# Causal mask of the transposed scores: a select on Pool over the exponentials in place of mask matmuls

## The chip, the cores and the metric

The kernel runs on one core of one Trainium2 chip. The metric is device time in microseconds for one launch. The engines are TensorE (PE in the profile, PEld its weight loads), VectorE (DVE), ScalarE (ACT), GpSimd (POOL, here called Pool) and SyncE (SP), which issues the DMAs. Each runs its own instruction stream, and they meet by semaphores.

## The reference

The input is 8 sequences of 512 tokens with 128 channels. Layer 1 is an attention of 16 heads with 8 channels each without a mask; layer 2 is an attention of the same size with a causal mask, and then a mixture of four small expert networks for each token. Both start with a normalization and add their result to a residual. Cut to the masked part:

```python
q = _rms(heads(wq), qn_w)
k = _rms(heads(wk), kn_w)
v = heads(wv)
scores = jnp.einsum('bhqd,bhkd->bhqk', q, k) * HD ** (-0.5)
causal = jnp.tril(jnp.ones((T, T), bool))
scores = jnp.where(causal[None, None], scores, -jnp.inf)
attn = jax.nn.softmax(scores, axis=-1)
ao = jnp.einsum('bhqk,bhkd->bhqd', attn, v).transpose(0, 2, 1, 3).reshape(B, T, C) @ wo.T
```

## The kernel before, in words

The whole network is kept on the chip, one sequence after the other. An attention runs in two passes over the scores. In the first pass (task "score", lines 1064 to 1080) TensorE computes for one head and one block of 128 queries the scores with the queries on the partitions, and VectorE takes the negated maximum of each row (L846). These maxima go into spare rows of the queries (L853, L855), which are transposed anew (task "max_rows", L1090). In the second pass (task "shifted", lines 1092 to 1107) TensorE computes the scores transposed, with 128 keys on the partitions and the queries along the free dimension, already shifted by the maxima; ScalarE takes the exponential from PSUM into the tile probs (L697). One step covers four heads (a group) and one block of 128 keys, in two halves of two heads each, which use the two PSUM buffers wide0 and wide1 in turn. The task "values" (lines 1109 to 1120) multiplies the exponentials of a step with the values and a column of ones (L1118) and sums up the four key blocks of a group in PSUM (pv). There are 4 groups with 4 key blocks, so 16 steps (STEPS) an attention, and values of a step is issued two steps later (LAG = 2). The ring of probs has 4 places (RING).

Masked are the diagonal blocks of layer 2 alone (layer is 1 in the code, which counts from 0); blocks before the diagonal are left out (c0 is the first query that a key block touches, so a step is 512, 384, 256 or 128 queries wide), and behind it nothing is masked. In the first pass a second matmul adds -1e30 to the diagonal block of the scores (L1079, an identity times the constant mask_qk), in the second pass likewise (L1106, mask_kq), once for each head. These are 4 masks a step at L1106, 64 a sequence, 512 in all.

The order of the work is one list of tasks, written out by hand, that every engine walks (walk) and of which each takes its own part: TensorE the matmuls, ScalarE the copies and exponentials, VectorE maxima, normalizations and sums, Pool small arithmetic. So the order of the instructions of each engine follows the list. The attention of layer 2 of one sequence (the masked half, 16 steps) runs beside the end of layer 1's attention and the preparation of the next sequence (the table BESIDE2 says at which half step which task stands); the attention of layer 1 of the next sequence runs beside the experts of the one before (BESIDE1). The slots are: one start, one second sequence, a loop over 6 sequences, and two halves at the end in which ever less is left to run beside: the last masked half runs alone. Scores of the coming attention are computed ahead, between the steps (TILES2, TILES1).

Pool's tasks around the change, in the order of the list: "stats" (the power of -1/2 of the variance, L577 and L593, which VectorE waits for in "apply", L772 and L775), "keep_y" (L601 to L606: waits for the output's store, then two copies), "parts_in_rows" (L615 to L617: three instructions that write the keys' parts into k_tok), "res1" (two additions, L577), and "project" of layer 2. In the masked half, stats 0 stands behind step 0, stats 1 behind step 1, keep_y behind step 2, stats 2 behind step 4, stats 3 behind step 5, parts_in_rows in step 6 and res1 behind it. Pool has no part in "shifted". SyncE loads the next sequence's x when res1 is done, and stores each result.

"values" waits on TensorE for the exponentials by the semaphores wide_free of the two buffers (function written), which ScalarE raises with each exponential, and in the first key block of a group also until pv has been read (ot_ready):

```python
written(now, ("shifted", layer, i, 0), ("shifted", layer, i, 1))
first, per = step_of(now, layer, i)
if kb == 0 and first > 0:
    pe.wait_ge(ot_ready, now.count(first // BLOCKS, per // BLOCKS))
```

## Time and profile before

| what | us |
| --- | --- |
| median of 3 runs | 1521.81 |
| lowest and highest of these | 1520.47 and 1533.33 |
| span of the profiled execution, first to last instruction | 1529.5 |

The profile comes from one execution, and the list of times gives no separate time for it; its span alone lies between the second and the third of the runs. Busy shares over the span are TensorE 80%, weight loads 40%, VectorE 66%, ScalarE 52% and Pool 12%. A masked half takes some 75 us and an unmasked one 97 to 105. Times in the timeline count from the span's first instruction. The duration of a matmul in the profile holds its latency through the array; the starts of two that follow each other tell what one costs in a row. In a timeline an instruction with x2 or more stands for several of one line that follow each other, with the time from the first's start to the last's end.

### The profile page before, as it was taken

Reading aid. Unit: us, or ns where it says so; the run is one execution under the profiler, and the core shown is the slowest. Engines: PE = TensorE matmul, PEld = TensorE weight load, DVE = VectorE, ACT = ScalarE, POOL = GpSimd, SP = SyncE. Lnnn points to the kernel's source line nnn. Section 1 sums busy time; section 2 is a strip of 40 time slices with the busy share of each in tenths; the row PEclk is TensorE's granted clock in tenths of the full one; section 3 lists DMA queues with packets and bytes.
Section 4 is the critical chain, followed back from the end, with each engine's and each line's share of the span. In section 5 each row is a group of like instructions: output and inputs, shape, how many; then the busy total and the mean of one; then the engine's idle time right before and its main releaser. Section 6 shows DMA issues by size and latency. Waiting matters only on the chain.

```text
span 1529.5 us, 24767 instructions
## 1 busy us (share of the span) xinstructions
PE 1221.3 (80%) x8370; PEld 612.5 (40%) x8370; DVE 1005.2 (66%) x2361; ACT 790.5 (52%) x916; POOL 189.4 (12%) x239
## 2 busy tenths in 40 slices
PE   1795689888787897878977887878978789878877
PEld 1333234433443434524444344434335244454544
DVE  1675878786487847786567865877467875754522
ACT  1274275546454683647545574546736476453252
POOL 8103001210030100210012100301002010110000
PEclk8599799989998999989999899989999899978688
DMA  2000000000000000000000000000000000000000
GB/s 67 8 1 8 0 1 1 9 0 1 9 1 8 1 1 9 8 1 1 1 9 8 1 1 9 8 1 1 1 9 1 1 1 1 8 1 1 7 1 7
DMA packets 12652, 8.19 MB, mean 5 GB/s; under 512 B 1129, under 2 KB 12526, under 8 KB 12526
## 3 DMA queue, kind: packets, MB, share of 16 engines
q1 hardware_dynamic: 12526, 6.50, 1.5%
q8 instruction: 81, 1.33, 0.4%
q14 instruction: 45, 0.37, 0.1%
HBM read 4.40 MB, written 2.10 MB: 4 GB/s over the span
## 4 chain that ended last, share of the span: by engine, by line
PE 41%; DVE 23%; issue 19%; ACT 8%; DVEq 6%; POOL 3%; POOLq 0%; DMA 0%; ACTq 0%
DVE neg_max L846 10%; PE score L1076 9%; PE pv L1118 7%; PE wide L1157 7%; DVEq L745 6%; PE wide L1103 5%; PE score L1169 4%; ACT probs L697 3%; PE turn L984 2%; ACT k_t L681 2%; PE wide L1060 1%; DVE x L947 1%; PE score L1079 1%; ACT room L719 1%; DVE bn L760 1%
## 5 line engine op out<-in xcount | busy, mean ns | idle before, releaser
L846 DVE TENSOR_REDUCE neg_max<-score 128x1 f32<-128x512 f32 (+3 forms) x1024 | 562.6, 586 | 239.4 <-PE score L1079 162.8
L697 ACT ACTIVATE probs<-wide 128x1024 f32<-128x1024 f32 (+3 forms) x512 | 430.9, 863 | 372.2 <-PE wide L1103 197.1
L1076 PE MATMUL score<-k_t,q_t 128*128 128x512 bf16 (+3 forms) x1024 | 369.1, 377 | 173.6 <-DVE neg_max L846 119.7
L1076 PEld LDWEIGHTS score<-k_t,q_t 128*128 128x128 bf16 x1024 | 100.8, 100 | 502.0 <-DVE neg_max L846 348.6
L1103 PE MATMUL wide<-q_t,k_t 128*128 128x512 bf16 (+3 forms) x1024 | 283.4, 349 | 15.4 <-ACT probs L697 6.4
L1118 PE MATMUL pv<-probs,v_one 128*32 128x512 f32 (+3 forms) x2048 | 241.8, 545 | 1.0 <-ACT probs L697 0.8
L1103 PEld LDWEIGHTS wide<-q_t,k_t 128*128 128x128 bf16 x1024 | 97.0, 100 | 97.4 <-ACT probs L697 29.1
L687 ACT ACTIVATE q_t<-turn 128x1024 bf16<-128x1024 bf16 x64 | 65.4, 1022 | 95.7 <-PE turn L1090 95.6
L1079 PE MATMUL score<-mask_qk,id_b 128*128 128x128 bf16 x512 | 113.1, 226 | 0.0
L1106 PE MATMUL wide<-mask_kq,id_b 128*128 128x128 bf16 x512 | 105.1, 226 | 0.0
L1157 PE MATMUL wide<-att_t,wt 128*128 128x512 f32 x144 | 76.0, 669 | 12.0 <-ACT k_t L681 6.8
L577 POOL TENSOR_TENSOR ms<-mv,eps 128x4 f32<-128x4 f32 x24 | 4.8, 199 | 634.2 <-DVE mv L763 634.2
L719 ACT ACTIVATE room<-wide 128x1024 f32<-128x1024 f32 x48 | 49.1, 1023 | 58.4 <-PE wide L1157 57.9
L947 DVE SCALAR_TENSOR_TENSOR x<-score,wts,x 128x96 f32<-128x96 f32 x128 | 40.7, 318 | 53.7 <-PE score L1169 45.2
L1118 PEld LDWEIGHTS pv<-probs,v_one 128*32 128x32 f32 x2048 | 41.3, 110 | 70.1 <-issue 62.1
L1169 PE MATMUL score<-wt,room 128*128 128x96 f32 x512 | 65.9, 290 | 3.4 <-ACT room L719 1.8
L1169 PEld LDWEIGHTS score<-wt,room 128*128 128x128 f32 x512 | 63.7, 205 | 6.7 <-DVE neg_max L846 3.6
L681 ACT ACTIVATE k_t<-wide 64x2048 bf16<-64x2048 bf16 x32 | 59.5, 1867 | 11.8 <-PE wide L1060 11.8
L615 POOL TENSOR_TENSOR k_tok<-rest,part 128x512 bf16<-128x512 f32 x16 | 18.4, 1152 | 379.5 <-DVE part L821 379.5
L1157 PE MATMUL wide<-room,wt 128*128 128x512 f32 x128 | 58.3, 598 | 5.8 <-ACT probs L697 3.8
L703 ACT ACTIVATE o_t<-pv 128x512 f32<-128x512 f32 x64 | 38.2, 597 | 42.3 <-PE pv L1118 42.1
L1079 PEld LDWEIGHTS score<-mask_qk,id_b 128*128 128x128 bf16 x512 | 51.6, 101 | 9.3 <-issue 5.6
(156 smaller groups left out, 1408.5 us busy)
## 6 DMA issues: line engine op xcount, KB each, us to landing
x<-in_L_attn_z_dram SPq DMA_DIRECT2D x8, 256.0 KB, 2.9
out_dram<-x SPq DMA_DIRECT2D x8, 256.0 KB, 2.3
room<-in_L_ffn_e_l_dram SPq DMA_DIRECT2D x2, 256.0 KB
room<-in_L_ffn_e_up_dram SPq DMA_DIRECT2D x2, 128.0 KB
room<-in_L_ffn_e_w_dram SPq DMA_DIRECT2D x2, 128.0 KB
room<-in_L_ffn_e_l_dram SPq DMA_DIRECT2D x2, 128.0 KB
room<-in_L_ffn_e_down_dram SPq DMA_DIRECT2D x2, 128.0 KB
room<-in_L_attn_w_qkv_dram SPq DMA_DIRECT2D x1, 192.0 KB
```

Of the source, the lines that this page charges most:

```text
L681: nc.scalar.activation(flat(k_t[layer][0:ROWS, 0, 4 * half:4 * half + 4, :]), flat(wide[buf][0:ROWS, :, :]).bitcast(BF16), ACT.Copy).then_ ...
L687: nc.scalar.activation(flat(q_t[layer][:, 2 * g:2 * g + 2, :]), turn[:, :].bitcast(BF16), ACT.Copy).then_inc(turn_free, 1)
L697: nc.scalar.activation(probs[:, i % RING, 2 * half:2 * half + 2, c0:], wide[buf][:, :, c0:], ACT.Exp).then_inc(wide_free[buf], 1)
L745: dve.drain()
L846: nc.vector.tensor_reduce(neg_max[:, layer, qb, h:h + 1], score[buf][:, 0:width], AX.X, ALU.max, negate=True).then_inc(score_free, 1)
L1076: ins = nc.tensor.matmul(score[buf][:, 0:width], q_t[layer][:, h // 2, P * qb:P * (qb + 1)], k_t[layer][:, h % 2, h // 2, 0:width], start= ...
L1079: ins = nc.tensor.matmul(score[buf][:, P * qb:width], id_b[:, :], mask_qk[:, :], start=False, stop=True)
L1103: ins = nc.tensor.matmul(wide[buf][:, k, c0:], k_t[layer][:, k, pair, P * kb:P * (kb + 1)], q_t[layer][:, pair, c0:], start=True, stop=not ...
L1106: ins = nc.tensor.matmul(wide[buf][:, k, c0:c0 + P], id_b[:, :], mask_kq[:, :], start=False, stop=True)
L1118: ins = nc.tensor.matmul(pv[32 * j:32 * j + 32, c0:], v_one[layer][:, kb, GROUP * g + j, :], probs[:, i % RING, j, c0:], start=(kb == 0), ...
L1157: ins = nc.tensor.matmul(wide[buf][:, a, :], wt[:, at + len(srcs) * a + k, :], moving, start=(k == 0), stop=(k == len(srcs) - 1))
L1169: ins = nc.tensor.matmul(score[buf][:, OUTC * e:OUTC * (e + 1)], hid[source][:, a, P * k:P * (k + 1)], wt[:, at + a, KEPT:], start=(a == 0 ...
```

## The change

The mask matmul L1106 is dropped, so the transposed scores above the diagonal stay in PSUM as they are and go through the exponential. A new task of Pool, behind the second exponential of each masked step, replaces those exponentials by zero in the diagonal blocks of the four heads. Values waits for it by a new semaphore, causal. The mask mask_qk of the first pass stays. The constant mask_kq goes, with the select and the cast that made it. In keep_y a drain is added. The diff, whole but for the context:

```diff
-        mask_kq = sb("mask_kq", [P, P], BF16)
...
+        causal = sem("causal")
...
-            nc.gpsimd.affine_select(out=mask_f[:, 1, :], in_=mask_f[:, 1, :], compare_op=ALU.is_ge, fill=MASKED,
-                                    base=0, pattern=[[1, P]], channel_multiplier=-1)
-
...
-            nc.gpsimd.tensor_copy(mask_qk[:, :], mask_f[:, 0, :])
-            nc.gpsimd.tensor_copy(mask_kq[:, :], mask_f[:, 1, :]).then_inc(consts, 1)
+            nc.gpsimd.tensor_copy(mask_qk[:, :], mask_f[:, 0, :]).then_inc(consts, 1)
...
                     add(credit[:, 3:4], eps[:, 0, 0:1], eps[:, 0, 0:1])
+                    pool.drain()
                     nc.gpsimd.tensor_copy(x1[:, :, :], x1_new[:, :, :])
...
+                elif name == "shifted" and args[0] == 1 and args[2] == 1:
+
+                    i = args[1]
+                    buf, _, _, used = wide_of(now)
+                    diagonal = probs[:, i % RING, :, P * (i % BLOCKS):P * (i % BLOCKS + 1)]
+                    pool.wait_ge(wide_free[buf], used)
+                    add(credit[:, 3:4], eps[:, 0, 0:1], eps[:, 0, 0:1])
+                    nc.gpsimd.affine_select(out=diagonal, in_=diagonal, compare_op=ALU.is_ge, fill=0.0,
+                                            base=0, pattern=[[0, GROUP], [1, P]], channel_multiplier=-1).then_inc(causal, 1)
+                    pool.drain()
...
-                                               q_t[layer][:, pair, c0:], start=True, stop=not layer)
-                        if layer:
-                            ins = nc.tensor.matmul(wide[buf][:, k, c0:c0 + P], id_b[:, :], mask_kq[:, :], start=False, stop=True)
+                                               q_t[layer][:, pair, c0:], start=True, stop=True)
...
                     written(now, ("shifted", layer, i, 0), ("shifted", layer, i, 1))
+                    if layer:
+
+                        pe.wait_ge(causal, now.seq(STEPS, i + 1))
```

## Rows read from the trace of the kernel before

**Rows 1.** The page's part 4, the chain that ended last

```profile
PE 41%; DVE 23%; issue 19%; ACT 8%; DVEq 6%; POOL 3%; POOLq 0%; DMA 0%; ACTq 0%
DVE neg_max L846 10%; PE score L1076 9%; PE pv L1118 7%; PE wide L1157 7%; DVEq L745 6%; PE wide L1103 5%; PE score L1169 4%; ACT probs L697 3%; PE turn L984 2%; ACT k_t L681 2%; PE wide L1060 1%; DVE x L947 1%; PE score L1079 1%; ACT room L719 1%; DVE bn L760 1%
```

**Rows 2.** Busy time of each engine by stretch, one masked half

```profile
core 0: us, PE busy (x) PEld busy (x) DVE busy (x) ACT busy (x) POOL busy (x), PEclk, DMA share, GB/s
...
600.00:675.10 75.10, 60.61 (x497) 32.24 (x495) 60.73 (x144) 37.60 (x52) 12.80 (x18) 0.91 0.02 5
```

**Rows 3.** Groups by line and form, the mask matmul; busy us, mean ns, idle before

```profile
L1106 PE MATMUL wide<-mask_kq,id_b 128*128 128x128 bf16 x512 | 105.1, 226 | 0.0
```

**Rows 4.** Timeline of a masked half; start, us, engine, line, operation

```profile
649.68 2.63 DVE L846 TENSOR_REDUCE neg_max<-score 128x1 f32<-128x512 f32 x4
...
650.66 0.38 PE L1103 MATMUL wide<-q_t,k_t 128*128 128x512 bf16 x1
...
650.88 0.22 PE L1106 MATMUL wide<-mask_kq,id_b 128*128 128x128 bf16 x1
...
650.93 0.38 PE L1103 MATMUL wide<-q_t,k_t 128*128 128x512 bf16 x1
```

**Rows 5.** The chain in order of time, first and last piece of L1106

```profile
245.15 0.06 PE wide L1106
...
1475.49 0.06 PE wide L1106
```

**Rows 6.** Groups by line and form, Pool's select in the setup and an addition

```profile
L577 POOL TENSOR_TENSOR res<-x,z 128x512 f32<-128x512 f32 x8 | 10.1, 1262 | 0.0
...
L552 POOL TENSOR_SCALAR_AFFINE_SELECT room<-room 128x128 f32<-128x128 f32 x1 | 0.3, 292 | 0.0
```

**Rows 7.** Timeline of Pool in keep_y

```profile
608.65 0.19 POOL L577 TENSOR_TENSOR credit<-eps 128x1 f32<-128x1 f32 x1
608.78 0.61 POOL L605 COPY x<-x_new 128x512 f32<-128x512 f32 x1
```

**Rows 8.** Timeline, exponentials, Pool's queue and values: steps 12, 6, 12, 15

```profile
651.40 1.02 ACT L697 ACTIVATE probs<-wide 128x1024 f32<-128x1024 f32 x1 [1.49 <-PE wide L1106]
...
653.46 1.06 PE L1118 MATMUL pv<-probs,v_one 128*32 128x512 f32 x8
...
629.83 1.03 POOL L617 COPY k_tok<-part 128x1024 bf16<-128x1024 bf16 x1
...
631.57 1.08 PE L1118 MATMUL pv<-probs,v_one 128*32 128x256 f32 x8
...
1460.05 1.94 ACT L697 ACTIVATE probs<-wide 128x1024 f32<-128x1024 f32 x2 [0.59 <-PE wide L1106]
...
1462.62 0.64 PE L1118 MATMUL pv<-probs,v_one 128*32 128x512 f32 x4
...
1475.42 0.66 ACT L697 ACTIVATE probs<-wide 128x256 f32<-128x256 f32 x2 [0.80 <-PE wide L1106]
...
1476.19 0.19 PEld L1118 LDWEIGHTS pv<-probs,v_one 128*32 128x32 f32 x8 [0.56 <-ACT probs L697]
```

**Rows 9.** Timeline of TensorE, the start of values behind three waits

```profile
604.81 0.22 PE L1079 MATMUL score<-mask_qk,id_b 128*128 128x128 bf16 x1
...
604.96 1.07 PE L1118 MATMUL pv<-probs,v_one 128*32 128x512 f32 x8
```

**Rows 10.** Groups by line and form, one normalization step with and without Pool beside

```profile
L775 DVE TENSOR_SCALAR n<-y_new,rstd 128x128 f32<-128x128 f32 x32 | 28.6, 953 | 1.2 <-POOL rstd L593 1.2
...
L775 DVE TENSOR_SCALAR n<-y,rstd 128x128 f32<-128x128 f32 x32 | 6.9, 280 | 3.2 <-POOL rstd L593 3.2
```

**Rows 11.** Timeline of step 1, its exponentials and VectorE

```profile
603.59 1.60 ACT L697 ACTIVATE probs<-wide 128x768 f32<-128x768 f32 x2
...
604.75 1.11 DVE L772 TENSOR_SCALAR z<-x,mv,rstd 128x128 f32<-128x128 f32 x4
```

**Rows 12.** Busy time by stretch, two unmasked halves; columns as in rows 2

```profile
320.20:425.20 105.00, 88.73 (x547) 41.85 (x548) 64.71 (x153) 62.21 (x64) 6.90 (x8) 0.95 0.02 4
500.30:600.00 99.70, 84.71 (x548) 40.41 (x546) 63.79 (x151) 62.02 (x64) 6.90 (x8) 1.00 0.02 4
```

## The prediction

> **What bounds the kernel now.** I read four views in this order: the chain of waits over the whole span, the busy times by stretch, the timeline of one masked half, and the groups by line. In the chain the reader is to see that no engine holds the path alone: TensorE has 41% of it, VectorE 23%, and the mask matmul of the transposed scores, L1106, is not among the lines listed, the last of which has 1% [rows 1]. In the stretches the reader is to see that one masked half (the second attention of one sequence, 16 steps) takes 75.1 us, in which TensorE is busy 60.6 and VectorE 60.7 us, and that Pool works 12.8 us of it [rows 2]. So the two engines hand the path to each other, and work taken from TensorE shortens the span only where VectorE is not as late. Pool has room for more work; what counts is when its new work is done and whom it disturbs.
>
> **What is removed.** The group of L1106 has 512 matmuls with 226 ns each [rows 3], but that is latency. In the timeline a matmul of L1103 starts at 650.66, its mask at 650.88 and the next L1103 at 650.93 [rows 4]: a mask holds the engine for 0.05 to 0.06 us (about twice that where the clock is at the lower level). All 512 together are 512 x 0.056 = 28.7 us of TensorE's time, and that is the most that can come off. On the chain of waits lie 186 pieces of L1106, the first at 245.15, the last at 1475.49, each 0.06 us at the full clock [rows 5]; the sum of them, with those at the lower clock longer (0.11 us), is 12.4 us: 132 pieces with 9.1 us in the six masked halves that run beside the preparation of the next sequence, 54 with 3.4 us in the last two halves. This is the gain if everything on the path comes off. Not all will: between 649.68 and 652.31 VectorE runs four reductions in 2.63 us without a pause [rows 4], and the chain still goes through both masks of that half step, the first at 650.88, because the two paths are nearly level there; taking 0.11 us from TensorE gives nothing where the reductions follow each other anyway. Bounds 0 and 12.4 us; I take about three quarters, 9 us, as most pieces do end in a pause of VectorE. The setup's removed select (like the 0.29 us one of [rows 6]) and cast are hidden by the loads of the weights.
>
> **What is added on Pool.** Each of the 128 masked steps gets a one-element addition, a select over 4 x 128 elements of 128 partitions, and a drain. The trace has no select of this size. From below: the select over 128 elements in the setup took 292 ns [rows 6]. From above: the two-input addition over 512 elements took 1262 ns [rows 6]. Between them, the copy of 512 elements took 0.61 us [rows 7]. I take 0.61, since a select, like a copy, reads one tensor and writes one. The Trainium skill (GPSIMD Engine Reference, section 3.1, Elementwise) gives about 1.8 cycles an element for a one-input loop without data-dependent branches, from which I estimate 0.77 us; by it each select would be 0.16 us longer than by the trace's copy, and the terms below would grow by a quarter. From the end of the exponential to the start of values I add 0.05 for each of two semaphores and 0.13 from the start of the addition to that of the next instruction (608.65 to 608.78 [rows 7]): 0.84 us.
>
> **Whether values waits for it.** Values of a step is issued two steps later (LAG = 2), so the select has cover. I compared the end of the second exponential of a step with the first matmul of its values in all 128 masked steps. In the six halves the tightest is step 12: the exponential ends at 651.40 + 1.02 = 652.42, values starts at 653.46 [rows 8], 1.04 us for 0.84: covered. In step 6 Pool's queue matters: the new instructions stand behind the three of parts_in_rows, the last of which ends at 629.83 + 1.03 = 630.86; with 0.13 + 0.61 + 0.05 the mask is there at 631.65, values started at 631.57 [rows 8]: 0.1 us late, six times 0.1. Behind the wait on TensorE stand the following scores, and VectorE's maxima wait for those. The residual sum res1 moves 0.8 us later on Pool; its readers (the load of the next x on SyncE's queue and the projection of the next half) have tens of us. The variance step of normalization 0 comes about when Pool would be free again, so I put nothing on it. In the last two halves nothing is left to run ahead, and values follows closely: 1461.99 to 1462.62 is 0.63 us, 1476.08 to 1476.19 is 0.11 [rows 8]. Two steps like the first and one like the last in each of these halves are late by 0.21 and 0.73 us: 2 x (0.42 + 0.73) = 2.3 us. Together 2.9; with a select of 1.26 us the delay is 1.49, step 12 is 0.45 late and step 6 0.73, six times 1.2 = 7 us, and in each of the last two halves seven steps with 0.1 to 1.0 us of cover are late by 5.3 in sum: 18 us in all. The bounds are 0 and 18.
>
> The extra wait itself also stands in TensorE's queue. Before the values of step 0, with three waits, the first matmul starts 604.96 - 604.81 = 0.15 us after the mask of the scores [rows 9], 0.10 more than a mask takes: 0.03 a wait. 128 x 0.03 = 4 us at the most, and it can't gain, as a satisfied wait only adds; mostly it lies under the wait for the exponentials. I take 0.5.
>
> **What Pool does to VectorE.** In the groups the same normalization step L775 takes 280 ns an instruction in the experts and 953 in preparation [rows 10], where it runs beside Pool's copies of parts_in_rows: an instruction of VectorE can stand still for as long as Pool's. The new selects fall on such instructions too. In step 1 the exponentials end at 603.59 + 1.60 = 605.19, so the select would run from about 605.4 to 606.0, in the middle of the four instructions of L772 that run from 604.75 for 1.11 us [rows 11] and lie on the chain. By the same comparison the select of step 5 meets the normalization of y_new, the copies of keep_y (pushed back by the select of step 2 and by the added drain) meet the normalization n, and the selects of steps 12 and 13 meet the head norms. That is five places on the chain in a half, each between 0 and 0.61 us: 0 to 3.0 us a half, 0 to 18 in six. I take under half, 1.3 us a half, 8 us in all, because whichever instruction came first may as well hold up Pool, which has slack. The rows show the blocking for an instruction with one source; if two-source instructions like the head norms are spared, three places are left and the 8 us become 5. The Trainium skill (SBUF — State Buffer, section Who interferes with whom) says that Pool shares a pair of ports with VectorE, that single-source copies and tensor_scalars in a two-port mode and instructions with two SBUF inputs collide with Pool, while a tensor_reduce never does. By that rule all five places collide and the maxima stay untouched; the rows of L775 agree with it for its one-source half, and no row here shows the other.
>
> **Sum.** -9 + 2.9 + 0.5 + 8 = +2.4 us on the profiled execution's span of 1529.5 us, 0.16% more. The times file lists no run of its own for that execution; its span lies 7.7 us above the median of the three runs (1521.81) and under the highest (1533.33), so I carry the ratio over: 1521.81 x 1.0016 = 1524 us.
>
> **The clock** moves on its own. The unmasked half has the same work each time, yet takes 105.0 us at a mean granted clock of 0.95 (105 x 0.05 / 0.5 = 10 us of it at 1.2 GHz, the most of them just ahead of the masked half) and 99.7 at 1.00 [rows 12]: one such stretch is worth 5.3 us. Of the five like halves three had it whole, one in part. A masked half of another length can add or drop some; I allow for two of them, 5.3 x 2 = 11 us, to either side.
>
> **Rivals.** (a) The path is TensorE's after all: the full 12.4 us come off, Pool costs nothing, and two of the cold stretches vanish: -12.4 - 10.6 = -23 us, 1499. For it: 41% of the chain. Against it: equal busy times in the half [rows 2], and the disturbance in [rows 10]. (b) Pool's select becomes the wait: it takes 1.26 us like the two-input addition, so values waits (18 us) and each collision costs VectorE twice as much (16 us, or 20 with the copies of parts_in_rows pushed apart): -9 + 18 + 20 = +29, 1551. Its place is the wait ahead of values in steps 6 and 12 and through the last two halves, and it decides from a select of about 0.9 us on. For it: Pool's arithmetic at 1262 ns. Against it: the select of 128 elements took less than a quarter of that, its fixed part included [rows 6]. (c) VectorE is the bound: nothing of the 9 us comes, the costs do: +11, or +22 with two more cold stretches: 1533 to 1544. For it: the unbroken reductions [rows 4]. Against it: pauses of VectorE for scores elsewhere in the half, 14 us of 75 idle [rows 2].
>
> **Chances.** Forecast 0.50, (a) 0.12, (b) 0.15, (c) 0.23, of which 0.09 beyond 1%. One per cent, 15 us, is about what a measurement of this kernel can tell from no change; the three runs shown differ by 12.9. So faster 0.12, within 0.64, slower 0.24. The range runs from 1507 (full gain, no disturbance) to 1543 (case (c) with both cold stretches); (a) and (b) beyond its ends are left out.
>
> **What would show it.** The L1106 group gone, 0.06 us less between pairs of L1103; a select of about 0.61 us, 128 times; in the list of waits a small sum for values waiting for Pool, most of it after 1311; L772 longer than now, by 0.1 to 0.2 us on average; the masked half at 74 to 77 us. Wrong would be a select over 0.9 us, TensorE waiting for Pool in every half, L772 unchanged (then it is faster than I say), or a masked half under 73 us.

## The result, and the profile after

The changed kernel takes 1538.62 us (median of 12 runs, 1530.44 to 1543.81), the kernel before 1526.74 (12 runs beside them, 1516.34 to 1533.33). The ratio is 1.0084 with a 95% interval of 1.0063 to 1.0106, so the change costs some 12 us. The forecast was 1524 in a range of 1507 to 1543, and "within 1%" as the likeliest outcome. The time lies in the range and the outcome came, but the sum said +2.4 us where +12 was measured, and its terms are further off than that. That the time still lies in the range is owed to luck and to the range's width.

Busy times on the page after (engine, us, share of the span, instructions) beside its span:

```profile
span 1538.2 us, 24217 instructions
...
PE 1190.0 (77%) x7743; PEld 580.6 (38%) x7858; DVE 1014.9 (66%) x2361; ACT 791.0 (51%) x916; POOL 294.1 (19%) x493
```

TensorE has less to do, Pool more, and VectorE, to which the change gives no instruction at all (2361 as before), is busy 9.7 us longer (1005.2 on the page before). An engine that gets longer with the same instructions is being held up by something; the groups say where. First three groups of the kernel before:

```profile
L772 DVE TENSOR_SCALAR n<-z,mv,rstd 128x128 f32<-128x128 f32 x32 | 8.9, 341 | 2.2 <-POOL rstd L593 2.2
...
L798 DVE TENSOR_TENSOR hstep<-hstep,hrstd 128x128 f32<-128x128 f32 x24 | 7.0, 293 | 1.8
...
L853 DVE CAST q_tok<-neg_max 128x16 bf16<-128x16 f32 x64 | 13.1, 205 | 5.9
```

Groups by line and form of the kernel after (busy us, mean ns | idle before; VectorE's L779, L782, L853, L860 and L802 to L807 are L772, L775, L846, L853 and L795 to L800 of the kernel before):

```profile
L853 DVE TENSOR_REDUCE neg_max<-score 128x1 f32<-128x512 f32 x640 | 417.4, 686 | 119.5 <-PE score L1083 56.0 <-PE score L1086 44.0 <-remote 8.1
...
L622 POOL TENSOR_SCALAR_AFFINE_SELECT probs<-probs 128x512 f32<-128x512 f32 x128 | 83.5, 653 | 0.0
...
L782 DVE TENSOR_SCALAR n<-y_new,rstd 128x128 f32<-128x128 f32 x32 | 25.0, 841 | 1.3 <-POOL rstd L589 1.2
...
L860 DVE CAST q_tok<-neg_max 128x16 bf16<-128x16 f32 x64 | 14.9, 232 | 5.9
...
L779 DVE TENSOR_SCALAR y_new<-x_new,mv,rstd 128x128 f32<-128x128 f32 x32 | 11.2, 412 | 0.7 <-POOL rstd L589 0.7
...
L779 DVE TENSOR_SCALAR z<-x,mv,rstd 128x128 f32<-128x128 f32 x32 | 10.8, 401 | 9.4 <-POOL rstd L589 9.4
L779 DVE TENSOR_SCALAR n<-z,mv,rstd 128x128 f32<-128x128 f32 x32 | 10.6, 394 | 2.2 <-POOL rstd L589 2.2
...
L807 DVE SCALAR_TENSOR_TENSOR hrstd<-hstep,hrstd 128x128 f32<-128x128 f32 x24 | 9.1, 377 | 1.8
...
L805 DVE TENSOR_TENSOR hstep<-hstep,hrstd 128x128 f32<-128x128 f32 x24 | 8.8, 366 | 1.8
...
L802 DVE SCALAR_TENSOR_TENSOR hstep<-hsum,hrstd 128x128 f32<-128x128 f32 x24 | 7.6, 315 | 3.1 <-issue 1.7
```

The mask group of [rows 3] is gone, and the select stands there with 653 ns. The three normalizations took 8.9 us each before and take 10.6 to 11.2 now, the head norms 7.0 each before and 7.6 to 9.1, the small cast to q_tok 13.1 and now 14.9: 12.2 us more in sum. One group is shorter, L782 (953 ns in [rows 10], now 841): before, the first addition of res1 (1.26 us from 630.84) still runs beside its end, and now the select of step 6 does (0.66 us from 637.65). The maxima of L853 take 686 ns in both kernels: these reductions are not held up by Pool.

In the list of waits after (engine, what waits <- what it waits for: us, times, longest us) values does wait for the select, in step 6 of each of the six masked halves that run beside a preparation too (TensorE idle for 0.76 us each time):

```profile
PE pv L1126 <- POOL probs L622: 10.6, 18, 1.5
...
PEld pv L1126 <- POOL probs L622: 5.6, 6, 0.9
```

The chain that ended last, which answers to [rows 1], can't be compared: part 4 of the page after begins

```profile
issue 61%; PE 12%; POOL 10%; DVE 8%; DVEq 3%; POOLq 3%; ACT 2%; ACTq 0%
```

but the trace of this execution has only 948 and 985 records of the 1024 matmuls of L1083 and L1110 (L1076 and L1103 before), so a chain through a missing one is easily lost in "issue". I went by stretches and timelines instead.

I measure a half from the start of its first exponential to that of the next half. The busy times by stretch (columns as in [rows 2]) of two masked halves of the kernel after and the six us in the second of them in which the clock falls:

```profile
605.64:680.55 74.91, 55.43 (x428) 26.84 (x432) 61.43 (x144) 37.55 (x52) 25.84 (x50) 0.93 0.02 5
...
784.35:861.40 77.05, 57.68 (x428) 28.06 (x432) 61.67 (x143) 37.59 (x51) 25.83 (x50) 0.90 0.02 4
798.00:804.00 6.00, 5.29 (x31) 2.87 (x32) 3.33 (x9) 2.43 (x4) 0.40 (x1) 0.72 0.01 3
```

Five of the six masked halves that run beside a preparation take 76.7 to 77.3 us, one takes 74.9. Before they took 74.7 to 75.3 (75.1 in [rows 2]). The six add up to 450.2 us before and 460.1 after: +9.9, more than the whole span's +8.7. The rest of the span moved by -1.2 us. So the loss of this execution sits in five halves, some 2 us in each. They share a stretch at 14 to 18 us into the half where the granted clock falls to 1.2 GHz (0.72 on average over the six us shown). No masked half of the kernel before has a fall there, nor has the one that took 74.9.

The kernel before has falls too, but later in its halves: the six us that begin 29 us into the half of [rows 2] have a mean granted clock of 0.72 as well,

```profile
629.00:635.00 6.00, 5.32 (x44) 2.89 (x41) 5.30 (x7) 3.04 (x7) 4.36 (x4) 0.72 0.03 10
```

and the same place of the long half at 784.35 has 1.00. Over a whole half the granted clock is 0.91 before and 0.90 in the long halves now. My estimate from these rows is that 75.10 x 0.09 / 0.5 = 13.5 us of the half ran at 1.2 GHz before, and 77.05 x 0.10 / 0.5 = 15.4 us now. The 1.9 us more at half the clock are worth 1 us at the most, so the fall can't be all of the loss.

The timeline of the kernel after around that place, Pool first, then VectorE, then TensorE:

```profile
790.11 0.75 POOL L622 TENSOR_SCALAR_AFFINE_SELECT probs<-probs 128x512 f32<-128x512 f32 x1
...
794.22 0.64 POOL L622 TENSOR_SCALAR_AFFINE_SELECT probs<-probs 128x512 f32<-128x512 f32 x1
...
795.49 0.61 POOL L602 COPY x<-x_new 128x512 f32<-128x512 f32 x1
796.04 0.66 POOL L603 COPY y<-y_new 128x512 f32<-128x512 f32 x1
...
797.76 0.64 POOL L622 TENSOR_SCALAR_AFFINE_SELECT probs<-probs 128x512 f32<-128x512 f32 x1
...
789.51 1.42 DVE L779 TENSOR_SCALAR z<-x,mv,rstd 128x128 f32<-128x128 f32 x4
...
795.89 1.40 DVE L779 TENSOR_SCALAR n<-z,mv,rstd 128x128 f32<-128x128 f32 x4
...
797.98 0.48 DVE L860 CAST q_tok<-neg_max 128x16 bf16<-128x16 f32 x1
...
801.10 0.89 DVE L853 TENSOR_REDUCE neg_max<-score 128x1 f32<-128x512 f32 x2 [1.10 <-PE score L1086]
803.09 0.42 DVE L853 TENSOR_REDUCE neg_max<-score 128x1 f32<-128x256 f32 x1 [1.09 <-PE score L1086]
...
799.00 0.34 PE L1083 MATMUL score<-k_t,q_t 128*128 128x384 bf16 x1 [0.71 <-DVE neg_max L853]
...
800.35 0.61 PE L1083 MATMUL score<-k_t,q_t 128*128 128x512 bf16 x1
```

Read it from the top. The select of step 1 (790.11) lies inside the normalization z, which takes 1.42 us for 1.11 in [rows 11], and the select itself is stretched to 0.75. The copies of keep_y stand behind the select of step 2 (794.22 to 794.86), its drain and their own drain, so they run from 795.49 to 796.70, beside the normalization n (from 795.89), which takes 1.40 us. Then the select of step 3 (797.76) lies on the cast to q_tok, 0.48 us where a cast takes 0.21 in the kernel before. TensorE sits idle for 0.71 us before the score at 799.00 (0.18 at the same place before, below), and soon after a score that takes 0.39 us at the upper level takes 0.61 (800.35): the clock is at 1.2 GHz, and now VectorE waits twice for 1.1 us for scores. The score at this place in the kernel before:

```profile
793.72 0.34 PE L1076 MATMUL score<-k_t,q_t 128*128 128x384 bf16 x1 [0.18 <-DVE neg_max L846]
```

The half at 605.64 is the control within the same execution. Its rows at this place:

```profile
616.75 1.40 DVE L779 TENSOR_SCALAR n<-z,mv,rstd 128x128 f32<-128x128 f32 x4
...
618.85 0.47 DVE L860 CAST q_tok<-neg_max 128x16 bf16<-128x16 f32 x1
...
619.86 0.34 PE L1083 MATMUL score<-k_t,q_t 128*128 128x384 bf16 x1 [0.71 <-DVE neg_max L853]
...
620.75 0.39 PE L1083 MATMUL score<-k_t,q_t 128*128 128x512 bf16 x1
```

The same stretched n, the same cast, the same 0.71 us of idle time, but the score keeps its 0.39 us, and the half takes 74.91 us. So within this execution the fall goes with 2.1 us a half, and the stretched instructions alone don't bring it. But the two halves begin differently too (see the last section), and e2 below takes 77 us a half without this fall. That the falls are the loss is not shown.

### The profile page after: what moved, and what is told of

Same layout as the page of the kernel before. It is cut to its first block, busy times and chain, and to the rows that moved or that the text cites. A ratio compares the mean times of both kernels' runs of the same rounds, so it can differ in the third digit from the quotient of the medians.

```text
span 1538.2 us, 24217 instructions
## 1 busy us (share of the span) xinstructions
PE 1190.0 (77%) x7743; PEld 580.6 (38%) x7858; DVE 1014.9 (66%) x2361; ACT 791.0 (51%) x916; POOL 294.1 (19%) x493
## 4 chain that ended last, share of the span: by engine, by line
issue 61%; PE 12%; POOL 10%; DVE 8%; DVEq 3%; POOLq 3%; ACT 2%; ACTq 0%
DVE neg_max L853 4%; DVEq L752 3%; PE score L1083 3%; POOL probs L622 3%; POOL rstd L589 2%; PE pv L1126 2%; PE wide L1110 2%; POOLq L624 2%; PE wide L1165 1%; POOL k_t L562 1%; POOL k_tok L613 1%; ACT probs L704 1%; PE wide L1067 1%; PE turn L991 1%; PE wide L1040 1%
## 5 line engine op out<-in xcount | busy, mean ns | idle before, releaser
L853 DVE TENSOR_REDUCE neg_max<-score 128x1 f32<-128x512 f32 (+3 forms) x1024 | 563.3, 586 | 241.6 <-PE score L1086 165.6
L1083 PE MATMUL score<-k_t,q_t 128*128 128x512 bf16 (+3 forms) x948 | 345.6, 380 | 192.0 <-DVE neg_max L853 143.1
L1083 PEld LDWEIGHTS score<-k_t,q_t 128*128 128x128 bf16 x1024 | 101.7, 101 | 530.0 <-DVE neg_max L853 386.9
L1110 PE MATMUL wide<-q_t,k_t 128*128 128x512 bf16 (+3 forms) x985 | 263.1, 353 | 19.2 <-ACT probs L704 6.7
L1126 PE MATMUL pv<-probs,v_one 128*32 128x512 f32 (+3 forms) x2048 | 242.3, 546 | 13.7 <-POOL probs L622 10.6
L573 POOL TENSOR_TENSOR credit<-eps 128x1 f32<-128x1 f32 x136 | 29.1, 214 | 847.7 <-ACT probs L704 843.6
L1110 PEld LDWEIGHTS wide<-q_t,k_t 128*128 128x128 bf16 x1024 | 85.8, 101 | 90.5 <-ACT probs L704 27.5
L622 POOL TENSOR_SCALAR_AFFINE_SELECT probs<-probs 128x512 f32<-128x512 f32 x128 | 83.5, 653 | 0.0
L726 ACT ACTIVATE room<-wide 128x1024 f32<-128x1024 f32 x48 | 49.2, 1024 | 56.3 <-PE wide L1165 55.9
L843 DVE COPY k_t<-wide 64x2048 bf16<-64x2048 bf16 x32 | 39.2, 1227 | 24.4 <-PE wide L1067 24.1
```

The costliest lines, as they stand in the source:

```text
L622: nc.gpsimd.affine_select(out=diagonal, in_=diagonal, compare_op=ALU.is_ge, fill=0.0, base=0, pattern=[[0, GROUP], [1, P]], channel_multip ...
L726: ins = nc.scalar.activation(hid[target], wide[buf][:, :, :], fn)
L853: nc.vector.tensor_reduce(neg_max[:, layer, qb, h:h + 1], score[buf][:, 0:width], AX.X, ALU.max, negate=True).then_inc(score_free, 1)
L1083: ins = nc.tensor.matmul(score[buf][:, 0:width], q_t[layer][:, h // 2, P * qb:P * (qb + 1)], k_t[layer][:, h % 2, h // 2, 0:width], start= ...
L1110: ins = nc.tensor.matmul(wide[buf][:, k, c0:], k_t[layer][:, k, pair, P * kb:P * (kb + 1)], q_t[layer][:, pair, c0:], start=True, stop=True)
L1126: ins = nc.tensor.matmul(pv[32 * j:32 * j + 32, c0:], v_one[layer][:, kb, GROUP * g + j, :], probs[:, i % RING, j, c0:], start=(kb == 0), ...
```

## The experiments

All twelve were timed in five rounds; e1 to e4, e5 to e8 and e9 to e11 each share a chip and the runs of the kernel before on it. The table gives the ratio to the kernel before with its 95% interval, and from the profiled execution the span, the six masked halves, the six unmasked ones behind them, and the last two masked halves with what follows each of them (all us). e1, e5, e6 and e7 have no mask on the transposed scores.

| kernel | ratio [interval] | span | masked | unmasked | last two |
| --- | --- | --- | --- | --- | --- |
| before | 1 | 1529.5 | 450.2 | 615.2 | 127.5 + 91.0 |
| changed | 1.0084 [1.0063, 1.0106] | 1538.2 | 460.1 | 616.4 | 124.9 + 91.4 |
| e1 nothing on Pool | 0.9891 [0.9868, 0.9915] | 1507.4 | 443.3 | 609.4 | 119.8 + 87.4 |
| e2 both masks | 1.0079 [1.0049, 1.0108] | 1541.6 | 462.8 | 617.3 | 120.9 + 92.3 |
| e3 keep_y early | 1.0007 [0.9987, 1.0028] | 1522.3 | 453.1 | 610.9 | 123.3 + 90.8 |
| e4 and res1 late | 1.0015 [0.9999, 1.0031] | 1526.2 | 457.2 | 608.8 | 122.0 + 91.4 |
| e5 selects, no wait | 0.9975 [0.9954, 0.9996] | 1518.8 | 458.7 | 604.3 | 122.0 + 88.5 |
| e6 wait, no selects | 0.9983 [0.9963, 1.0002] | 1526.5 | 442.3 | 617.1 | 128.5 + 91.1 |
| e7 as e5, keep_y late | 1.0012 [0.9990, 1.0035] | 1529.2 | 459.0 | 615.2 | 119.8 + 89.3 |
| e8 matmul masks at the end | 1.0005 [0.9986, 1.0024] | 1527.6 | 456.9 | 610.7 | 122.8 + 89.3 |
| e9 before, keep_y early | 0.9986 [0.9968, 1.0004] | 1520.1 | 447.9 | 615.8 | 117.9 + 90.7 |
| e10 no drain in keep_y | 1.0043 [1.0023, 1.0062] | 1536.2 | 460.6 | 616.1 | 121.8 + 91.4 |
| e11 steps split, 10 on Pool | 0.9920 [0.9889, 0.9951] | 1511.1 | 444.5 | 609.1 | 122.6 + 91.0 |
| e12 steps split, 12 on Pool | 0.9949 [0.9927, 0.9971] | 1514.9 | 444.9 | 612.8 | 120.7 + 92.0 |

**e1 and e2: the two halves of the change by themselves.** e1 is the changed kernel without the select and without the wait for it; e2 has both, the matmuls of before and the selects.

```diff
-                elif name == "shifted" and args[0] == 1 and args[2] == 1:
...
-                    if layer:
-
-                        pe.wait_ge(causal, now.seq(STEPS, i + 1))
```

> The changed kernel without its selects, their additions and drains and without the wait of values: the mask of the transposed scores is left out altogether, so that only the removal of the 512 matmuls is timed. Theory A (Pool's selects stop VectorE, TensorE runs dry behind it and its clock falls) and theory B (values waits for Pool) both want the gain of the removed matmuls in full here: 6 to 12 us under before (ratio 0.992 to 0.996), the masked half at 73.5 to 74.5 us against 75.0 before and 77.0 changed, no stretch at the lower clock 15 us into the half. Theory C (VectorE is the bound, the matmuls were worth nothing) wants the time of before, ratio 0.999 to 1.001, and a masked half of 75 us.

```diff
-                                               q_t[layer][:, pair, c0:], start=True, stop=True)
+                                               q_t[layer][:, pair, c0:], start=True, stop=not layer)
+                        if layer:
+                            ins = nc.tensor.matmul(wide[buf][:, k, c0:c0 + P], id_b[:, :], mask_kq[:, :], start=False, stop=True)
```

> The changed kernel with the 512 mask matmuls put back: both ways of masking at once, so that only Pool's part is timed against before. A: Pool's whole cost without the gain, 15 to 20 us over before (ratio 1.010 to 1.013), VectorE's L772 group still at 0.39 to 0.41 us an instruction. B: values comes later by the matmuls, so it waits less for Pool: under the changed kernel's 1.008, 1.003 to 1.007. C: the matmuls are free, so the time of the changed kernel, 1.008.

Without Pool's part the removed matmuls are worth 1.09%, 16.6 us of 1523.63, more than the 6 to 12 us that A and B wanted; so C is out where Pool has no part. Pool's part costs 0.79%, 12 us, with the matmuls in place, where A wanted 15 to 20 (the interval just reaches it), and from e1 to the changed kernel 1.0084 - 0.9891 = 1.93%, some 29 us. The two don't add up. The same difference read the other way: from e2 to the changed kernel, with the selects in both, the removal of the 512 matmuls goes from 1.0079 to 1.0084. Nothing of its gain is to be seen there, as C wanted.

e2 also tells whether the fall of the clock at 14 to 18 us is the loss. One of its masked halves, and the six us that begin 14 us after its start:

```profile
609.48:686.80 77.32, 59.92 (x489) 32.17 (x494) 61.83 (x143) 37.59 (x51) 25.60 (x50) 0.90 0.02 4
...
623.48:629.48 6.00, 5.08 (x44) 3.65 (x44) 4.27 (x10) 3.18 (x4) 0.68 (x3) 1.00 0.01 3
```

The normalization n takes 1.45 us there and the cast to q_tok 0.53, and TensorE is idle for 0.77 us before the score at the place of 799.00 above: the delays of the changed kernel. But the clock stays at 1.00 at 14 to 18 us in all six halves, and they still take 76.4 to 77.8 us, 12.6 us more in sum than before, at a mean granted clock close to that before. So Pool's part alone costs 2.1 us a half without this fall, while VectorE is busy only 1.1 us longer (61.83 for 60.73 in [rows 2]).

In e1's profile the masked halves are 6.9 us shorter in sum than before, the rest of the profile's gain lies where nothing was removed or little: in the unmasked halves (-5.8) and at the end (-11.3), where the granted clock is higher. The stretch of the last but one masked half and what follows it shows this best. First the kernel before, then e1:

```profile
1310.96:1438.47 127.51, 102.11 (x673) 61.70 (x672) 67.94 (x185) 49.94 (x65) 10.99 (x17) 0.80 0.01 3
```

```profile
1300.24:1420.01 119.77, 90.47 (x603) 51.09 (x608) 67.78 (x186) 49.88 (x65) 11.05 (x17) 0.90 0.01 3
```

VectorE's and ScalarE's busy times are the same; the granted clock is 0.80 against 0.90. But e9 below, which has all its matmuls and the time of before, takes 117.90 us there at 0.93:

```profile
1311.48:1429.38 117.90, 90.90 (x676) 53.17 (x674) 67.91 (x185) 49.96 (x64) 11.02 (x17) 0.93 0.01 3
```

So how much of the 11.3 us is owed to the matmuls is not shown by one execution of each; the 1.09% of all runs stands.

**e3, e9, e7 and e10: the place of keep_y.** e3 puts keep_y one place earlier in the list, so that its copies stand ahead of the select of step 2:

```diff
-    (5, "attention 2", "keep_y"),
+    (4, "attention 2", "keep_y"),
```

> The changed kernel with keep_y half a step earlier in the order, ahead of the select of step 2 on Pool, as it ran before the change. A: the copies no longer meet the normalization n (its instructions at 0.34 us again instead of 0.39), VectorE is 0.3 us earlier there; if this is what makes the clock fall 15 us into the half, those falls go and the masked half is at 75 to 75.5 us: ratio 1.000 to 1.003. If the fall comes from the other collisions, 1.006 to 1.008. B and C: no difference to the changed kernel, 1.008.

e9 is the control: the same line alone in the kernel before. e7 is e5 (below) with keep_y back at its place. e10 is the changed kernel without the drain in keep_y, whose small addition writes a column of its own.

> The kernel before, with only keep_y moved from place 5 to place 4, as in the run with keep_y early; no select, all mask matmuls. Theory A (keep_y's place costs something only where the selects push its copies back; the kernel before has no fall of the clock at 15 us into a masked half): no difference, 0.998 to 1.002, masked halves 74.5 to 75.5 us. Rival B (the move gains by itself, so that it hides a loss in the run with keep_y early and says nothing of the selects): what that run gained on the changed kernel comes here too, 0.991 to 0.994.

> The changed kernel without the drain in keep_y (its small addition writes a column of its own, so that nothing has to be drained); selects, their drains and the wait stay. Theory A (the copies of keep_y stand behind the select of step 2 and its drain, and that pushes them into the normalization n; keep_y's own drain adds little): the falls of the clock at 15 us stay, n above 385 ns, 1.006 to 1.010. Rival B (keep_y's own drain is what makes them late): falls gone in most halves, n near 340 ns, 0.999 to 1.003.

One line takes the changed kernel from 1.0084 to 1.0007: 0.77%, 11.8 us. In the timeline of e3, Pool and VectorE at the same place of the same half:

```profile
789.05 0.61 POOL L602 COPY x<-x_new 128x512 f32<-128x512 f32 x1
789.61 0.61 POOL L603 COPY y<-y_new 128x512 f32<-128x512 f32 x1
...
790.88 1.10 DVE L779 TENSOR_SCALAR n<-z,mv,rstd 128x128 f32<-128x128 f32 x4
...
792.68 0.21 DVE L860 CAST q_tok<-neg_max 128x16 bf16<-128x16 f32 x1
```

The copies end at 790.22, before n begins; n and the cast have their old durations, the select of step 3 comes after the cast, and none of the six masked halves has a fall of the clock at 14 to 18 us; two of them have a longer one later and take 77 us all the same. e4 and e8 below, with keep_y early and level with e3 in time, have 457.2 and 456.9 us in their masked halves for e3's 453.1, so how the 11.8 us divide over the stretches is not shown. e9 shows that this is no gain of the move itself: 0.9986, an interval that holds 1. e10 came out between the two expectations. n stays at 394 ns, and the falls stay in five of six halves, as theory A said, so the select of step 2 with its drain is enough to push the copies into n. Yet the ratio is 0.4% lower than the changed kernel's, and the profiled execution, masked halves 460.6 us in sum, doesn't show where that comes from. This part stays open.

**e5, e6 and e7: collisions or waits.** Both e5 and e6 start from e3. In e5 the selects work on a tile that nobody reads, at the same times, and values doesn't wait. In e6 two one-element additions and a drain stand in the place of each select, and values waits for them.

```diff
...
-                    diagonal = probs[:, i % RING, :, P * (i % BLOCKS):P * (i % BLOCKS + 1)]
+                    diagonal = dump[:, :, :]
...
-                        pe.wait_ge(causal, now.seq(STEPS, i + 1))
```

> The run with keep_y early, but Pool's selects work in place on a scratch tile of the same shape at the same moments, and values does not wait for them: the mask of the transposed scores is left out, and what is left of Pool's part is its use of the memory ports. Between the run without selects (ratio 0.989) and the one with keep_y early (1.001) there are 12 thousandths, 18 us. A: VectorE's delays at z, y_new and the head norms, about 1.4 us in each of six halves as the groups show, 6 to 10 us with what the clock adds: ratio 0.993 to 0.997. B: nothing without the wait, 0.989 to 0.991.

```diff
...
-                    nc.gpsimd.affine_select(out=diagonal, in_=diagonal, compare_op=ALU.is_ge, fill=0.0,
-                                            base=0, pattern=[[0, GROUP], [1, P]], channel_multiplier=-1).then_inc(causal, 1)
+                    add(credit[:, 4:5], eps[:, 0, 0:1], eps[:, 0, 0:1])
+                    pool.drain()
+                    add(credit[:, 5:6], eps[:, 0, 0:1], eps[:, 0, 0:1]).then_inc(causal, 1)
```

> The run with keep_y early, but in place of each select two additions of one element with a drain between them, about as long and hardly touching memory, and values waits for the last: the mask of the transposed scores is left out, and what is left of Pool's part is the wait. A: the waits listed for values in the run with keep_y early are 14 us in sum, most of them beside other waits in the last two halves: 4 to 9 us over the run without selects, ratio 0.992 to 0.995. B: the whole loss, ratio 0.999 to 1.002.

> The changed kernel with keep_y where it has it, the selects on a scratch tile and no wait of values: against the run of the same with keep_y early this shows what the meeting of the copies with the normalization n costs by itself. A: the fall of the clock 15 us into the half is made by VectorE's delay alone, so it is there again and the ratio is 5 to 8 thousandths over that of the run with keep_y early, 0.999 to 1.004. B: values' wait for Pool has a part in it; without it the fall is not there and the two runs are within 2 thousandths.

Against e1 each of the two costs about the same, 0.84% and 0.92%, and together (e3) they cost 1.16%, not the sum. But they cost it at different places. One masked half of e5, then of e6, then of e1:

```profile
774.74:851.34 76.60, 58.81 (x435) 29.33 (x434) 61.58 (x143) 37.70 (x51) 25.71 (x50) 0.88 0.01 4
```

```profile
601.80:675.65 73.85, 57.87 (x434) 28.69 (x432) 59.62 (x143) 37.69 (x51) 21.66 (x66) 0.90 0.02 5
```

```profile
602.20:675.88 73.68, 56.73 (x428) 28.64 (x432) 60.48 (x143) 37.78 (x51) 12.87 (x18) 0.90 0.02 4
```

With the selects VectorE is busy 61.58 us in the half, and the half takes 76.6; with the wait alone 59.62 and 73.85, the length that it has without selects or wait. In the six masked halves the collisions cost 458.7 - 443.3 = 15.4 us, the waits -1.0. What e6 loses lies outside of them, in the unmasked halves (+7.7) and at the end (+12.4), and there the clock is lower: its stretch at the end, against e1's above,

```profile
1306.86:1435.34 128.48, 100.87 (x608) 58.91 (x607) 68.01 (x186) 49.66 (x64) 22.83 (x65) 0.79 0.01 3
```

has a granted clock of 0.79. Over the kernels that stretch goes with the clock and not with the way of masking: 119.8 us at 0.90 (e1), 122.0 at 0.88 (e5), 124.9 at 0.84 (changed), 127.5 at 0.80 (before), 128.5 at 0.79 (e6). The lower clock belongs to e6 and not to one execution of it: its twelve runs have a granted clock of 0.904 to 0.913, the six of e1 0.920 to 0.922. That the waits themselves cause it is not shown. e5 came just above A's range and far from B's; e6 came above A's range, with an interval that reaches into B's. e7 came 0.37% above e5: keep_y's place costs less where nobody waits for the selects than the 0.77% of the full kernel. In e7 the fall at 14 to 18 us is there in four of the six masked halves, so values' wait is not needed for it; but these halves take 459.0 us in sum for e5's 458.7, which have no fall at that place. So a fall at this place is not by itself a longer half.

**e4 and e8: two repairs that did nothing.** e4 moves the additions of res1 behind the select of step 7, in front of which they stand on Pool (the select of step 7 is done 4.2 us after its exponential in the changed kernel). e8 leaves the last two masked halves with matmul masks and no wait. Both start from e3.

```diff
-    (13, "preparation 1", "res1"),
...
+    (15, "preparation 1", "res1"),
```

> The same as the run with keep_y early, and res1 a step later in the order, behind the select of step 7 in place of ahead of it. B: values of step 7 no longer waits 4.2 us from its exponential (Pool done after 0.9 us, as in other steps), the masked half is shorter by 0.3 to 0.8 us than in the run before, 2 to 5 us in all. A: the wait of step 7 is gone too, but the time is within 1.5 us of the run with keep_y early, as VectorE sets the end there.

```diff
-                    if layer:
+                    if layer and now.slot not in SLOTS[3:]:
```

> The run with keep_y early, and in the last two masked halves, in which values follows closely on the exponentials, the mask matmuls of before in place of Pool's selects; the whole mask is computed. A and B: the waits of values after 1300 us go (9 us in the list), the 124 matmuls come back (at most 3.4 us on the chain): 2 to 5 us under the run with keep_y early, ratio 0.997 to 0.999. If the clock decides the last two halves: within 1.5 us of it, 1.000 to 1.002.

Neither ratio differs from e3's. In e4 the waits for Pool shrink from 14.4 to 12.6 us in the list of waits, and the time doesn't. In e8 the end takes 122.8 + 89.3 us for e3's 123.3 + 90.8. So the wait of step 7 and those at the end are not what the changed kernel loses by, unless in e8 the matmuls that come back (at most 3.4 us on the chain) hide it. That waits cost nothing does not follow: e6, with a wait and no selects, takes 0.92% more than e1.

**e11 and e12: each step by the better way.** From e3, with the select only in steps that neither meet VectorE's instructions nor stand behind other work on Pool; the others keep their matmul and have no wait. e12 gives steps 6 and 7 back to Pool.

```diff
+BY_POOL = (0, 2, 3, 4, 8, 9, 10, 11, 14, 15)
...
-                elif name == "shifted" and args[0] == 1 and args[2] == 1:
+                elif name == "shifted" and args[0] == 1 and args[2] == 1 and args[1] in BY_POOL:
...
+                        if layer and i not in BY_POOL:
+                            ins = nc.tensor.matmul(wide[buf][:, k, c0:c0 + P], id_b[:, :], mask_kq[:, :], start=False, stop=True)
...
```

> keep_y early, and each masked step by one way alone: matmul masks in steps 1, 5, 6, 7, 12 and 13, where the prediction and the traces saw the select meet VectorE or stand behind other work of Pool; selects in the other ten, in all eight halves. Theory A (the cost sits at these places): ten sixteenths of the 16.6 us that the matmuls are worth, some 10 us, less 2 to 4 for what is left: 0.994 to 0.997. Rival B (each delay anywhere gives back what the matmuls gain, by way of the clock): 0.999 to 1.003.

> As the run with the steps split, but the matmul masks stay only in steps 1, 5, 12 and 13, where the select meets an instruction of VectorE; steps 6 and 7, where it stands behind parts_in_rows and res1 and TensorE waits for it, have the select again. keep_y early. Theory A (what the split gains over keep_y early alone, 1.0007 to 0.992, is the collisions): 0.990 to 0.994. Rival B (it is the waits of steps 6 and 7): 0.997 to 1.001. Between them, 0.994 to 0.997: both.

e11 is faster than the kernel before by 0.8%, 13.7 us by the medians (1513.47 against 1527.21), and faster than the changed kernel by 1.6%. e12, which differs from e3 only in steps 1, 5, 12 and 13, has 0.9949 against 1.0007, in the range that was expected for both causes together: taking four selects of sixteen off VectorE's instructions gives 0.58%, 8.8 us, although 128 matmuls come back. Steps 6 and 7 make the other 0.29%, with intervals that overlap. Two groups of e12 (L785 and L811 are L779 and L805 of the changed kernel):

```profile
L785 DVE TENSOR_SCALAR n<-z,mv,rstd 128x128 f32<-128x128 f32 x32 | 8.9, 340 | 2.2 <-POOL rstd L595 2.2
...
L811 DVE TENSOR_TENSOR hstep<-hstep,hrstd 128x128 f32<-128x128 f32 x24 | 7.0, 293 | 1.8
```

All three normalizations (339 to 341 ns) and all three head norms (292 to 293) have their duration of before again, with 96 selects still running. The masked halves divide by this, with next to no overlap: 74.7 to 77.8 us in all eight kernels with selects on these steps, 73.2 to 74.8 in the four without (e1, e6, e11, e12).

## Why the prediction was right or wrong

**The gain of the matmuls, -9 us with 12.4 as the most:** measured -16.6 (interval of the ratio: -13 to -20), beyond the bound. That is the gain without Pool's part. In the masked halves the step held: of the 9.1 us that lay on the chain there, e1's six halves lost 6.9, three quarters. What failed is the premise that the pieces on the chain are the most that can come off. In e1's profile TensorE's clock is higher in stretches that hold no mask or few, and the time there falls too; whether the removal does this is open, since e9 has such an end with all its matmuls.

**The waits of values, +2.9:** the list of waits has 16.2 us in 24 waits, and only 6.0 of them lie after 1311, where I had expected most. Three sizes were off. The select is done 0.86 us after the end of its exponential at best and values starts after 0.97, not 0.84. In step 6, put at 0.1 us late, TensorE stands idle for 0.76 us in each of the six halves. And the select of step 7, behind both additions of res1, was not worked out at all. What the waits cost in the end is open. e6 shows that they leave the length of the masked halves alone, yet it takes 0.92% more than e1 outside of them; after e12 only 0.58% over e1 is left for the waits of twelve steps, a matmul in four of sixteen steps and the rest of Pool's work together.

**The select at 0.61 us:** 0.653 on average, 0.64 where it meets nothing; the choice of the copy as the nearest row was right, and rival (b), which needed 0.9, is out. The Trainium skill (GPSIMD Engine Reference, section 3.1, Elementwise), from whose figure I had estimated 0.77 us, is above the measurement here.

**Pool stops VectorE, +8, 1.3 us a half at five places:** the mechanism and the places were right, and so was VectorE's own delay. VectorE is busy 61.39 to 61.67 us in the halves of the changed kernel and of e3 that are shown, 59.93 and 60.34 in two of e12: 1.1 to 1.7 us a half (0.7 to 0.9 against the 60.73 of [rows 2], where L782 is still longer). z, n, y_new and the head norms are all longer, and e12 gains 8.8 us by freeing four of the steps. What was too small is what the delay costs: the sum took it that a half grows by as much as VectorE's work, and it grows by 2.1 us with the matmuls in place (e2) and by 16.8 / 6 = 2.8 us without them (e1 to the changed kernel). The two-source head norms are not spared, which the rows before could not show. The Trainium skill (SBUF — State Buffer, section Who interferes with whom) had said so, and that reductions stay untouched; the groups agree on both, with a head norm that goes from 293 to 366 ns and with 686 unchanged. I missed the cast to q_tok.

**The step that failed** is the sum's -9 beside the costs. It takes the removed matmuls' gain as the same whether Pool's part is there or not. Alone the removal gives 1.09% (e1); with the selects in place nothing of that is to be seen, 1.0079 with the matmuls (e2) and 1.0084 without. Pool's part, 2.9 + 0.5 + 8 = 11.4 us in the sum, measured 12 us with the matmuls in place. So the change costs about what Pool's part costs. Why the gain goes when the selects come is in part open. The timeline shows the scores waiting for a later VectorE (0.71 us before the score at 799.00, 0.18 before), where time taken from TensorE buys nothing, and the clock falling earlier in the half; the runs don't part the two.

**The clock**, with 11 us to either side: that it moves on its own was too simple. e6 has a lower clock than e1 in every run, so part of it belongs to the kernel. But the kernel before and e9 have nearly the same work and time, and one stretch of theirs takes 127.5 us at 0.80 and 117.9 at 0.93. I had counted keep_y as one collision of five, worth at most 0.61 us a half; e3 prices its place at 11.8 us. Step by step in this order, the 29 us from e1 to the changed kernel are 11.8 for keep_y's place (e3), 8.8 for the selects of steps 1, 5, 12 and 13 against matmuls there (e12), and 8.8 (0.58%) for what e12 still has over e1; in another order the shares may differ, as the parts don't add up. The lower end of the range, 1507, is 2 us below what its own reason gives (1521.8 - 12.4 = 1509).

**Rival (c)** comes nearest in time (+11, measured +12) and in its account: with the selects in place nothing of the gain is seen, and the costs are. It is wrong for the kernel before, where e1 gains 1.09%; that VectorE alone is the bound after the change is not shown. (a) is out as the fate of the change, though e1, with Pool's part taken away, comes near its 1499: 1508.

**The signs named ahead:** L1106 gone, the select near 0.61, and masked halves of 74 to 77 us came true (three of the six are up to 0.3 us above). So did one sign of being wrong: TensorE waits for Pool in every half, in step 6. The normalizations are longer by 0.05 to 0.07 us an instruction over all, less than the 0.1 to 0.2 said, since only part of them meets Pool.

## What to carry to other kernels

Before giving Pool a new instruction in a full pipeline, lay it on the timeline of VectorE and on Pool's own queue: what matters is less its duration than whom it meets and which older task it pushes behind it onto somebody. Measure the removed and the added work apart and together; here a removal that is worth 1.1% alone shows no gain beside the added work, and one line in the list of tasks and a choice by step turned a loss of 0.8% into a gain of 0.8%. When a fall of the clock stands at a new place, compare the granted clock of the whole stretch before and after, and look for a run that is as slow without the fall, before taking it for the cause.

## What the runs showed of the hardware that was not expected

A cast of 128x16 elements that takes 0.21 us alone took 0.48 under a select of Pool (797.98), more than twice. The select itself also gives way: 0.75 us at 790.11, under z, against 0.64. And the same kernel's halves take two lengths in one execution: 77.0 us at a granted clock of 0.90 and 74.9 at 0.93 in the changed kernel, with the same collisions in both. In e3, too, halves have two lengths, 74.97 and 76.82 us:

```profile
779.79:854.76 74.97, 55.59 (x429) 27.19 (x433) 61.39 (x144) 37.53 (x51) 25.64 (x50) 0.93 0.02 5
...
600.32:677.14 76.82, 58.22 (x429) 29.43 (x434) 61.64 (x143) 37.67 (x51) 25.62 (x50) 0.88 0.02 4
```

VectorE's busy time is 61.4 and 61.6, the clock 0.93 and 0.88. The halves begin differently. The first 1.5 us of the two above, in e3, and then of the halves at 605.64 and 784.35 of the changed kernel:

```profile
779.79:781.29 1.50, 1.19 (x9) 0.45 (x8) 1.31 (x4) 1.50 (x2) 0.00 (x0) 1.00 0.00 0
...
600.32:601.82 1.50, 1.50 (x8) 0.76 (x6) 1.08 (x2) 1.02 (x1) 0.00 (x0) 0.60 0.00 0
```

```profile
605.64:607.14 1.50, 1.19 (x9) 0.45 (x8) 1.31 (x4) 1.50 (x2) 0.00 (x0) 1.00 0.00 0
...
784.35:785.85 1.50, 1.50 (x8) 0.75 (x6) 1.07 (x2) 1.02 (x1) 0.00 (x0) 0.59 0.00 0
```

In e3 both long halves begin while the clock is still at 1.2 GHz from the unmasked half ahead of them, and all four short ones begin at 2.4 GHz; in the changed kernel four of the five long ones begin low, the first of them does not. So the end of one half goes with the length of the next; that it decides it is not shown.
